# Ten tables by one-hot products into one feature buffer, in a recommendation tower

### What does this kernel compute?

```python
e = jnp.stack([tbl_f[ids[:, f]] for f in range(26)], axis=1)
combined = jnp.concatenate([dense[:, None, :], e], axis=1)
interactions = jnp.einsum('bfd,bgd->bfg', combined, combined)
flat = interactions[:, iu, ju]                      # triu_indices(27, k=1)
h = jnp.concatenate([dense, flat, dense], axis=1)   # 512 x 607
h = jnp.maximum(h @ W_top1 + b_top1, 0.0)           # 512
h = jnp.maximum(h @ W_top2 + b_top2, 0.0)           # 256
y = h @ W_top3
```

### What does the change do?

A tenth table, one of 1250 rows in 10 chunks, is looked up by products, and 16 tables are gathered (64 indirect DMAs in groups of four). The chunks are of 128 rows, the tables padded. The ids of all ten tables are loaded once, as 16-bit numbers, in four transfers; the constants and the first table's ids come by ScalarE's queue, and the first table comes in two halves. The product of a table takes the high and the low part of a chunk one after the other; the low parts are made two chunks at a time between VectorE's one-hot chunks, which go into a ring of 16. The products use four banks; ScalarE copies two tables at a time straight to the features, one or two tables after TensorE made them. The features of all samples are in one buffer, so `fixed_t` and VectorE's copies of it are gone. The second part of the weights is loaded into `z`, and no gather waits for it. The weights come in four pieces between the last tables. The order of the work is unrolled, and the pairs of units 0 and 1 of tile 2 are no longer interleaved.

```diff
+SMALL = [f for f in range(TABLES) if ROWS[f] == 1000]
+MEDIUM = [f for f in range(TABLES) if ROWS[f] == 1250]
+ONEHOT = SMALL + MEDIUM[:1]
+ACT_CHUNKS = [2, 2, 1, 2, 2, 1, 2, 2, 1, 3]
+LO_CHUNKS = 2
+PRODUCT_BANKS = 4
+RING = 16
+IDS_GROUPS = [(0, 1), (1, 4), (4, 7), (7, 10)]
...
-        w1_more = rows[:, TILES - 1].rearrange("p g d -> p (g d)")[:, 0:KTILES * NEURONS_1].rearrange(
-            "p (k n) -> p k n", k=KTILES)
+        w1_more = z[:, :, :, :].rearrange("p t k s -> p (t k s)").rearrange("p (k n) -> p k n", k=KTILES)
-        fixed_t = sb("fixed_t", [P, FIXED, BATCH])
-        feats = [sb(f"feats_{b}", [P, P * SLOTS]) for b in "ab"]
+        feats = sb("feats", [P, BATCH * SLOTS])
...
-                if t == TILES - 1:
-                    pool.wait_ge(w1_summed, 1)
...
+            def product(i):
+
+                b, bank = i % BUFFERS, i % PRODUCT_BANKS
+                if i >= PRODUCT_BANKS:
+                    pe.wait_ge(product_copied, (i - PRODUCT_BANKS) // 2 + 1)
+                if i:
+                    pe.wait_ge(hi_done, i + 2)
+                for c in range(CHUNKS[i]):
+                    if not i and c % (CHUNKS[0] // 2) == 0:
+                        pe.wait_ge(hi_done, c // (CHUNKS[0] // 2) + 1)
+                    place = (FIRST_CHUNK[i] + c) % RING
+                    if c < DVE_CHUNKS[i]:
+                        pe.wait_ge(dve_onehot, FIRST_DVE[i] + c + 1)
                     else:
+                        pe.wait_ge(act_onehot, FIRST_ACT[i] + c - DVE_CHUNKS[i] + 1)
+                    pe.matmul(gram[:, bank, :], table_hi[:, b, c, :], onehot[:, place, :],
                               start=(c == 0), stop=False)
+                    if c % LO_CHUNKS == 0:
+                        pe.wait_ge(lo_done, FIRST_LO[i] + c // LO_CHUNKS + 1)
+                    pe.matmul(gram[:, bank, :], table_lo[:, b, c, :], onehot[:, place, :],
+                              start=False, stop=(c == CHUNKS[i] - 1)).then_inc(chunk_used, 1)
...
-            pairs(2, [0, 1], interleaved=True)
-            second_layer(1, [0, 1])
+            transposes(2, [2])
+            second_layer(1)
+            transposes(2, [3])
+            pairs(2, [0, 1])
+            third_layer(1)
             pairs(2, [2, 3])
...
+            def copy_products(i):
+                act.wait_ge(chunk_used, FIRST_CHUNK[i + 2])
+                both = gram[:, i % PRODUCT_BANKS:i % PRODUCT_BANKS + 2, :].rearrange("p k s -> p s k")
+                act.activation(slots(0, BATCH, 1 + i, 2), both, ACT.Copy).then_inc(product_copied, 1)
...
+            split_first(0)
+            split_first(1)
+            make_onehot(0)
+            split(1)
+            for i in range(1, 4):
+                split(i + 1)
+                make_onehot(i)
+            copy_products(0)
+            split(5)
+            make_onehot(4)
+            split(6)
+            make_onehot(5)
+            copy_turned(0, [0, 1])
+            copy_products(2)
+            split(7)
+            make_onehot(6)
...
+            def compare(i, c):
+                n = FIRST_CHUNK[i] + c
+                if n >= RING:
+                    dve.wait_ge(chunk_used, n - RING + 1)
+                dve.tensor_scalar(onehot[:, n % RING, :], ids_bc[:, i, :], row_id[CHUNKS[i]][:, c:c + 1], None,
+                                  ALU.is_equal).then_inc(dve_onehot, 1)
+
+            def subtract(i, piece):
+                b, part = i % BUFFERS, slice(LO_CHUNKS * piece, LO_CHUNKS * (piece + 1))
+                dve.tensor_tensor(table_lo[:, b, part, :], table_raw[:, b, part, :],
+                                  table_hi[:, b, part, :].bitcast(F32), ALU.subtract).then_inc(lo_done, 1)
```

More of the change, by code:

```diff
@@ L31 @@
 I32 = mybir.dt.int32
+I16 = mybir.dt.int16
 ALU = mybir.AluOpType
@@ L42 @@
         12500, 12500, 1000, 1250, 1250, 1000, 1000, 12500, 1250, 1000, 12500, 1000, 1250]
[L45 to L48, removed]
+SMALL = [f for f in range(TABLES) if ROWS[f] == 1000]
+MEDIUM = [f for f in range(TABLES) if ROWS[f] == 1250]
+ONEHOT = SMALL + MEDIUM[:1]
 GATHERED = [f for f in range(TABLES) if f not in ONEHOT]
+K = len(ONEHOT)
+CHUNKS = [8 if f in SMALL else 10 for f in ONEHOT]
+ACT_CHUNKS = [2, 2, 1, 2, 2, 1, 2, 2, 1, 3]
+DVE_CHUNKS = [c - a for c, a in zip(CHUNKS, ACT_CHUNKS)]
+MOST = max(CHUNKS)
+FIRST_CHUNK = [sum(CHUNKS[:i]) for i in range(K + 1)]
+FIRST_DVE = [sum(DVE_CHUNKS[:i]) for i in range(K + 1)]
+FIRST_ACT = [sum(ACT_CHUNKS[:i]) for i in range(K + 1)]
+LO_CHUNKS = 2
+FIRST_LO = [c // LO_CHUNKS for c in FIRST_CHUNK]
 BUFFERS = 3
[L51 to L54, removed]
+PRODUCT_BANKS = 4
+RING = 16
+IDS_GROUPS = [(0, 1), (1, 4), (4, 7), (7, 10)]
+GROUP_OF = {first: g for g, (first, _) in enumerate(IDS_GROUPS)}
 TILES = BATCH // P
-FIXED = 1 + len(ONEHOT)
+FIXED = 1 + K
 SLOTS = 1 + TABLES
@@ L78 @@
 NT_1 = NEURONS_1 // P
+W1_PIECES = KTILES
 NT_2 = NEURONS_2 // P
@@ L176, in tower @@
         warm_up_set = sem("warm_up_set")
[L178 to L186, removed]
+        table_loaded = [sem(f"table_loaded_{b}") for b in range(BUFFERS)]
+        first_half_loaded = [sem(f"first_half_loaded_{h}") for h in range(2)]
+        ids_bc_loaded = [sem(f"ids_bc_loaded_{g}") for g in range(len(IDS_GROUPS))]
+        hi_done = sem("hi_done")
+        lo_done = sem("lo_done")
+        dve_onehot = sem("dve_onehot")
+        act_distance = sem("act_distance")
+        act_onehot = sem("act_onehot")
+        chunk_used = sem("chunk_used")
+        product_copied = sem("product_copied")
         rows_landed = [[sem(f"rows_{t}_{g}") for g in range(len(GROUPS))] for t in range(TILES)]
@@ L190, in tower @@
         turned_read = sem("turned_read")
[L191 removed]
+        dense_copied = sem("dense_copied")
         gram_unit = sem("gram_unit")
@@ L203, in tower, with slots @@
         out_stored = sem("out_stored")
-        wait_carrier = sem("wait_carrier")
-        def slots(t, first, count):
-            return feats[t % 2][:, :].rearrange("p (s f) -> p f s", f=SLOTS)[:, first:first + count, :]
+        def slots(first_sample, samples, first, count):
+            of_samples = feats[:, first_sample * SLOTS:(first_sample + samples) * SLOTS]
+            return of_samples.rearrange("p (s f) -> p s f", f=SLOTS)[:, :, first:first + count]
         def column_view(t, q, j, first_col):
@@ L232, in _ @@
             sp.dma_start(ids_sb[:, :, :], ids_gathered).then_inc(ids_loaded, 16)
[L234 to L254, removed]
+            for half in range(2):
+                part = slice(half * CHUNKS[0] // 2, (half + 1) * CHUNKS[0] // 2)
+                sp.dma_start(table_raw[:, 0, part, :], small_tables[0][:, part, :]).then_inc(first_half_loaded[half], 16)
@@ new lines, in load_table, with load_ids @@
+            def load_table(i):
+                if i >= BUFFERS:
+                    sp.wait_ge(lo_done, FIRST_LO[i - BUFFERS + 1])
+                sp.dma_start(table_raw[:, i % BUFFERS, 0:CHUNKS[i], :], small_tables[i]
+                             ).then_inc(table_loaded[i % BUFFERS], 16)
+            def load_ids(g):
+                first, end = IDS_GROUPS[g]
+                ids = ids_onehot[first:end, :].unsqueeze(0).to_broadcast([P, end - first, BATCH])
+                sp.dma_start(ids_bc[:, first:end, :], ids).then_inc(ids_bc_loaded[g], 16)
@@ new lines, in load_w1 @@
+            def load_w1(piece):
+                sp.dma_start(w1[:, piece, :], w1_first[:, piece, :]).then_inc(w1_loaded, 16)
+            load_table(1)
+            load_table(2)
+            load_ids(1)
+            load_table(3)
+            load_ids(2)
+            load_table(4)
+            load_ids(3)
+            load_table(5)
+            sp.dma_start(dense_sb[:, :], dense_t).then_inc(dense_loaded, 16)
+            load_w1(0)
+            load_table(6)
+            load_w1(1)
+            load_table(7)
@@ L255, in _ @@
+            load_w1(2)
             sp.wait_ge(w1_more_cleared, 1)
@@ L317, in transposes, with pairs @@
                     last.then_inc(turned_full, 1)
-            def pairs(t, units=range(UNITS), interleaved=False):
-                pe.wait_ge(feats_fixed, (4 if t < 2 else t + 3))
+            def pairs(t, units):
+                pe.wait_ge(dense_copied, 1)
                 pe.wait_ge(turned_read, (t + 1) * len(GROUPS))
                 if t < 2:
-                    for b in range(BUFFERS):
-                        pe.wait_ge(product_copied[b], ROUNDS + 1)
+                    pe.wait_ge(product_copied, K // 2)
                 else:
@@ L327, in pairs @@
                     pe.wait_ge(h1_dve, (t - 1) * NT_1 // 2)
-                for group in ([units] if interleaved else [[j] for j in units]):
+                for j in units:
                     for i in range(UNIT_SAMPLES):
                         k, column = divmod(i, PER_BANK)
[L332 to L340, removed]
+                        sample = UNIT_SAMPLES * j + i
```

(198 more changed lines are left out.)

102 lines of the change are left out of this document (29 added, 73 removed).

### What does the profiler show before the change?

One profiled execution on the slowest core, in us unless ns is written; L12 is line 12 of the kernel. 1 busy time (PEld: TensorE's weight loads), 2 busy tenths in 40 slices (PEclk: granted clock), 3 DMA queues, 4 the chain that ended last, 5 costly groups with the idle time before them and its releaser, 6 DMA issues.

```text
span 127.1 us, 3559 instructions
## 1 busy us (share of the span) xinstructions
PE 104.5 (82%) x1444; PEld 86.7 (68%) x1444; DVE 65.1 (51%) x148; ACT 75.5 (59%) x156; POOL 79.8 (63%) x72
## 2 busy tenths in 40 slices
PE   0004999999999998992599999998999894999992
PEld 0003776646556885471589999997999773998890
DVE  4106797596698592929403698920246320066211
ACT  4036697596698999929046666287167736355111
POOL 1878888888888888888777887878787720000000
PEclk9999999999999999999559999999999999599999
DMA  2996478576486999742121202112121210000000
GB/s 54 244 237 180 150 218 234 156 209 231 136 231 206 260 246 229 249 133 92 41 67 44 67 26 67 41 41 67 41 67 46 62 41 0 5 5 5 0 0 1
DMA packets 6218, 14.08 MB, mean 111 GB/s; under 512 B 1963, under 2 KB 2387, under 8 KB 6056
## 3 DMA queue, kind: packets, MB, share of 16 engines
q1 hardware_dynamic: 4028, 9.41, 26.5%
q0 software_dynamic: 2176, 4.46, 12.7%
HBM read 13.87 MB, written 0.00 MB: 109 GB/s over the span
## 4 chain that ended last, share of the span: by engine, by line
PE 43%; DMA 31%; DVE 10%; SPq 6%; issue 5%; ACT 4%; DVEq 0%; ACTq 0%
PE gram L335 23%; DMA ids_bc<-ids_onehot_dram 19%; PE gram L348 12%; DMA rows<-w_second_dram 11%; PE layer L361 4%; DVE onehot L537 3%; PE turned L316 3%; DVE z L555 2%; DVE table_lo L540 2%; ACT z L461 2%; SPq L239 2%; SPq L240 2%; PE layer L370 1%; ACT feats_b L454 1%; DVE feats_a L546 1%
## 5 line engine op out<-in xcount | busy, mean ns | idle before, releaser
L278 POOL DMA_INDIRECT rows<-tbl_dram,ids_sb x68 | 79.6, 1171 | 22.8 <-issue 20.4
L301 PE MATMUL gram<-onehot,table_hi 125*128 125x512 f32 x72 | 24.2, 461 | 12.2 <-DVE onehot L537 11.3
L537 DVE TENSOR_SCALAR onehot<-ids_bc,const_sb 125x512 fp32r<-125x512 int32 x54 | 23.0, 493 | 17.5 <-DMA ids_bc<-ids_onehot_dram 17.5
L555 DVE COPY_PREDICATED z<-mask_sb,gram 27x128 f32<-27x128 int32 (+1 forms) x64 | 17.8, 278 | 21.2 <-ACT z L461 19.9
L301 PEld LDWEIGHTS gram<-onehot,table_hi 125*128 125x128 f32 x72 | 13.8, 200 | 20.2 <-DVE onehot L537 17.1
L461 ACT ACTIVATE z<-gram 27x128 f32<-27x128 f32 (+1 forms) x64 | 16.3, 255 | 18.3 <-PE gram L335 17.7
L305 PE MATMUL gram<-onehot,table_lo 125*128 125x512 f32 x72 | 19.0, 407 | 0.8 <-DVE table_lo L540 0.8
L435 ACT ACTIVATE distance<-ids_bc,const_sb 125x512 f32<-125x512 int32 x18 | 12.1, 722 | 9.4 <-DMA ids_bc<-ids_onehot_dram 7.4
L305 PEld LDWEIGHTS gram<-onehot,table_lo 125*128 125x128 f32 x72 | 13.3, 192 | 6.4 <-DVE table_lo L540 3.7
L335 PE MATMUL gram<-feats_a 128*27 128x27 f32 x512 | 14.1, 193 | 3.1 <-DVE feats_b L546 3.1
L335 PEld LDWEIGHTS gram<-feats_a 128*27 128x27 f32 x512 | 13.7, 110 | 3.9 <-DVE feats_b L546 3.3
(11 more groups left out here) (21 smaller groups left out, 53.1 us busy)
## 6 DMA issues: line engine op xcount, KB each, us to landing
table_raw<-small_tables_dram SPq DMA_DIRECT2D x9, 448.0 KB
ids_bc<-ids_onehot_dram SPq DMA_DIRECT2D x9, 250.0 KB
rows<-tbl_dram,ids_sb POOLq DMA_INDIRECT x68, 5.1
w<-w_first_dram SPq DMA_DIRECT2D x1, 1024.0 KB
w_sb<-w_dram SPq DMA_DIRECT2D x1, 512.0 KB, 13.1
table_raw<-small_tables_dram SPq DMA_DIRECT2D x9, 52.0 KB
fixed_t<-dense_t_dram SPq DMA_DIRECT2D x1, 256.0 KB, 14.5
rows<-w_second_dram SPq DMA_DIRECT2D x1, 128.0 KB
```

The lines of the kernel that those rows point to most:

```text
L278: pool.indirect_dma_start(rows[:, t, n, :], None, tables[f], bass.IndirectOffsetOnAxis(ap=ids_sb[:, t, n:n + 1], axis=0),).then_inc(rows_l ...
L301: pe.matmul(gram[:, b, :], table_hi[:, b, c, :], onehot[:, b, c, :], start=(c == 0), stop=False)
L537: dve.tensor_scalar(onehot[:, b, c, :], ids_bc[:, b, :], row_id[:, c:c + 1], None, ALU.is_equal).then_inc(dve_onehot[b], 1)
L555: last = dve.copy_predicated(z_view(t, q, j), mask, column_view(t, q, j, 0))
```

### What were the times without the change?

| what | before |
|---|---|
| time, median of 3 | 129.98 us |
| the profiled execution: its span (its own time was not recorded) | 127.1 us |
| PE (TensorE) busy | 104.5 us, 82% |
| DVE (VectorE) busy | 65.1 us, 51% |
| ACT (ScalarE) busy | 75.5 us, 59% |
| POOL (GpSimd) busy | 79.8 us, 63% |
| bytes moved | 14.08 MB, 111 GB/s on average |
| one-hot chunks on VectorE, line 537 | 54 in 23.0 us busy, 17.5 us idle before them, for the ids' DMA |
| matmuls of the high parts, line 301 | 72 in 24.2 us busy |
| matmuls of the low parts, line 305 | 72 in 19.0 us busy |
| indirect DMAs on GpSimd, line 278 | 68 in 79.6 us busy |

### What did the forecast say?

Late ids for one-hot chunks, then last weights and VectorE's fixed-feature copies, bound the kernel until the pairs, TensorE afterwards. Pairs at 58.5 us gain 3.5 us, later parts 2 us: 5.5 us, so 124.5 us, range 120.0 to 129.0.

### Faster or slower?

New time over old: 0.9366, so faster.

The changed kernel took 121.89 us (median of four runs, 121.52 to 123.38) against 130.28 us for the kernel before (four runs, 128.84 to 130.63); the ratio is 0.9366, with a 95% interval of 0.9272 to 0.9461. The profiled execution took 121.52 us, with a span of 119.4 us; that of the kernel before had 127.1 us. Ratios throughout are of undisturbed runs; medians are of all runs.

What follows compares the result with a forecast made beforehand.

Steps and rivals of the forecast that it cites:

- When the first product starts: Start of TensorE's table products: with the small first transfers, the first product at about 8 us.
- The products: TensorE's table products: 82 chunks, so 164 products, at 2.11 us for eight, take 43.3 us.
- transposes and waits: Between the products: 20 transposes add about 3 us, and waits for late bytes or ScalarE add 2 to 3 us.
- The way from the products to the pairs: Between last product and first pairs: ScalarE's copy of the last two tables adds 1 to 2 us.
- Full DMA engines and a full ScalarE between 40 and 50 us: Late product stage: about 10.7 MB must land in some 42 us, again 254 GB/s, ScalarE busy; 2 to 3 us of waits.
- Tile 3's pairs no longer wait for gathers: Ahead of tile 3's pairs: the 2.6 us between the transposes' end at 104.45 and the pairs at 107.06 us go.
- The clock dip: Ahead of the pairs: the dip of the clock shrinks, worth about 1 us.
- Taking units 0 and 1 one after the other: Tile 2's pairs, no longer interleaved: a cost of 1.7 us, 3.56 us for 1.88.
- the part behind the start of the pairs: From the pairs' start to the end: tile 3's gathers, clock dip and units in sequence together gain another 2 us.
- The sum: Whole kernel: 3.5 us gained up to the pairs' start and 2 us behind it, 5.5 us in all.
- The way to the other side: Products end only at 64 us, through late tables or a lagging ScalarE: about 133 us; slower by over 2% had chance 0.11.

### Why was the prediction right in its direction and too small?

**The main cause.** The kernel before had two chains that ended almost together: TensorE's, held by late ids for the one-hot products and a slow way from the products to the pairs, and GpSimd's 68 gathers. The change shortened both. The pairs start 8.8 us sooner, and the last gather starts at 92.5 us instead of 101.9. Shortening the first chain alone wasn't enough: when the kernel before merely sent its ids to 128 partitions instead of 125, the fixed features were ready 13 us sooner, and the time fell only from 130.72 to 127.91 us, because TensorE then waited for gathered rows until 101.8 us. With four gathers fewer as well (one table's own features are missing then) it took 122.16 us, against 131.3 for the kernel before beside it, and its span, 119.3 us, was that of the changed kernel, 119.4. So earlier ids and fewer gathers are enough for the whole gain in the kernel before. What the tenth table does in the changed kernel is argued from this: its products fit into TensorE's time, and its gathers are gone from the other chain. Inside the changed kernel neither was taken back by itself: 68 gathers, or ids to 125 partitions, were not tried in it.

**When the first product starts: right in its number.** The prediction put it at 8 us, for the small first transfers; it was 8.02 us, 11.30 before. Most of it doesn't need them: with nothing changed but 128 partitions for the ids, the kernel before starts its first product at 8.67 us.

**The products: a term mis-sized, and the reason for the pairs' early start.** The prediction took 164 products at 2.11 us for eight, 43.3 us. Such a row ends with the whole length of its last product, 0.39 us, while the products start 0.23 us apart in a long row (measured from 11.3 to 14.3 us in the changed kernel), which is 37.7 us for 164. The whole stage, with 20 transposes and all waits, took 43.2 us, so transposes and waits took 5.5 us, where 3 and 2 to 3 us had been allowed. The waits were sized about right; the products were priced 5.6 us too high, and that is about the distance between the 58.5 us forecast for the pairs and the 53.16 measured. The way from the products to the pairs was right too: 1 to 2 us forecast, 1.9 measured.

**Full DMA engines and a full ScalarE between 40 and 50 us: a wrong reading, a right size.** The prediction feared that bytes would come late at 254 GB/s. In that stretch the changed kernel moves 53 GB/s, as the tables had landed sooner; TensorE waits 0.61 us there, for ScalarE, which is busy for 9.97 of the 10 us. What held the kernel before was the transfers that few engines carried: its mean was 201 GB/s from 16 to 25 us, and 267 with the ids on 128 partitions.

**Tile 3's pairs no longer wait for gathers, 2.6 us: the step that failed.** It was read from a gap between two pieces of the chain, ahead of the pairs at 107 us. The timeline of the kernel before shows that its waits were for ScalarE's copies (0.98 and 0.92 us); a gap of 0.80 us stands at the same place in the changed kernel, and the second layer of tile 2 (1.8 us) moved ahead of it. The gathers did matter, but as a floor close under the kernel before and not in that gap: their last one starts at 101.9 us, and with the ids on 128 partitions, where TensorE did wait for it, its rows were turned 2.6 us after its start. By that the rows would be there at about 104.5 us in the kernel before (an estimate), and it turns them at 105.85.

```profile
105.85 0.30 PE L316 MATMUL turned<-const_sb,rows 128*128 128x128 f32 x1 [0.98 <-ACT feats_b L454]
```

**The clock dip, 1 us: right in kind.** The kernel before had two: at its first pairs, where the granted clock was 0.50 from 60 to 66 us and 64 products took 3.19 us (146 take 4.12 us in the changed kernel), and at tile 3's pairs, whose 256 products fell from 8.36 to 6.96 us. The prediction had only the first. In the profiled executions the mean granted clock rose from 0.960 to 1.000. At the first pairs the time won was taken back by a new wait of 1.30 us ahead of tile 1's.

**Taking units 0 and 1 one after the other, 1.7 us: wrong as a cost.** With the interleaving put back, those products took 1.5 us less and the way to tile 2's first layer 0.4 us less, and the kernel took 122.82 us, no less than without it. In all, the part behind the start of the pairs was forecast 2 us shorter and is 1.1 us longer; between the first layers of tiles 0 and 2 it is 2.6 us longer, in part because the third layer of tile 1 now stands ahead of the latter.

**The sum.** 5.5 us were forecast, and 8.4 measured (130.28 to 121.89); between the two profiled executions it is 7.7 (127.1 to 119.4). The forecast fell short by 5.3 us at the start of the pairs, and 3.1 us of that was used up again behind it. That 124.5 us comes as near as it does is in part luck, as the two errors have opposite signs. The way to the other side that was named, tables or ScalarE so late that the products end at 64 us, did not come about. A weaker form of it did when the high and low parts were no longer multiplied in turn and the low parts made in one piece: one table came late, the pairs started at 58.06 us, and the kernel took 127.2 us.

### What carries over to other kernels?

Before a wait for a transfer is laid to bandwidth or to its late issue, look at the DMA share while it lands: here two to four tenths beside an idle engine meant that the transfer's shape put it on few DMA engines, and three more partitions halved its time. When one chain is shortened, price the next one first, here a count of gathers times the distance between their starts (1.25 us alone, about 1.5 us on average beside the other transfers), as it says how much of the gain can arrive. And take a rate from the distance between starts in a long row, not from the length of a short one.

### What did the runs show of the hardware that was not expected?

- A transfer of 250 KB to 125 partitions landed in about 10 us, one of 256 KB to 128 partitions in 5.1 us.
- The changed kernel's first products start 0.42 to 0.57 us apart from 8.0 to 10.7 us, and 0.23 us apart from 11.1 us on, with a granted clock of 1.00 in both stretches, from 0 to 10 and from 10 to 20 us.
- ScalarE copies the four turned tables of a group into the features in 658 ns on average with the four slots innermost; the copies of 512 elements before took 1249 ns (first buffer) and 1214 ns (second) on average with the samples innermost.
